# Context K/V inside the first layernorm, transposes drawn forward in the last four units, and 1/rms applied from PSUM

## The chip, the cores and the metric

The kernel runs on one core of one Trainium2 chip. The metric is the device time of one execution in microseconds; the median of three runs of the kernel before is 1655.86 us (1653.18 to 1657.88).

## What is computed

Two layers of gated cross attention and gated feed-forward over x (4 batches, 256 rows, 512 columns, fp32) and a context of 64 rows a batch:

```python
x = x + tanh(g_xattn[0]) * L0_xattn(layernorm(x), ctx, Wq, Wk, Wv, Wo)   # keys: x rows and context rows, 32 heads, 4 KV heads
x = x + tanh(g_ffn[0])   * L0_ffn(layernorm(x), Wg, Wu, Wd, ag, au, ad)  # inner 1376
x = x + tanh(g_xattn[1]) * L1_xattn(layernorm(x), ctx, mask, ...)        # keys: context only, 32 heads, 8 KV heads
x = x + tanh(g_ffn[1])   * L1_ffn(layernorm(x), W_gate, W_up, W_down)    # inner 1792
# in L1_xattn: q = rmsnorm(q), k = rmsnorm(k); attn = softmax(q k^T * scale + mask)
```

## The kernel before, in words

Every fp32 operand of a product is split into a part rounded to fp32r ("hi", a copy on ScalarE) and the rest ("lo", a subtraction on VectorE, or on GpSimd for weights), and a product is three passes, hi*hi, hi*lo and lo*hi (`project`, L435). No scheduler is at work: each engine's queue is written out by hand, and the five queues meet only in counted semaphores. So the order of the calls in each engine's function is the order of its work, and an instruction that waits holds all that stand behind it.

**Start.** `block.sync` (L342) issues the DMAs: eight tiles of x (L345), K and V weights of head 0 (L339), the context (L348), then the weight ring (L351). VectorE takes statistics (`ve_ln_stats`, L379), GpSimd makes 1/std (`po_ln`, L390), VectorE normalises (`ve_ln_norm`, L395), TensorE transposes (`pe_ln`, L403), ScalarE and VectorE split into xT_hi and xT_lo (L410, L416). GpSimd's queue is all four 1/std, then the lo parts of the K/V weights (`po_wkv`, L895) and of the context (L883), then of the q and o weights. TensorE's queue is all four batches' transposes, then K of context, rows half 0, rows half 1, then V of the same (`pe_attn0`, L605), then q.

**Layer 0's attention** runs KV head by KV head (g, four of them), 16 units each: a unit is one batch and two heads. In unit i (`pe_unit0`, L566; `ac_unit0`, L718; `ve_unit0`, L824) TensorE transposes the probabilities of unit i (`pe_pT`, three steps, L491), projects q four units ahead (`pe_q`), multiplies by V (`pe_pv`), makes the scores of unit i+2 (`pe_scores`) and multiplies by Wo (`pe_wo`). ScalarE makes pT_hi (L716), oT_hi, qT_hi and the exponentials (`ac_exp`, L665); VectorE makes pT_lo (L818, L821), gain (L789), oT_lo (L834), the row maxima (L783) and the additions to x (L811). Steps 0 and 1 of the transposes write bank_t0 and bank_t1, step 2 bank_t0 again, so it waits for VectorE's reading of step 0 (L506). In the last KV head no q is left to project from unit 12 on, and no scores from unit 14 on; units 14 and 15 carry the layernorm of the first two batches and the first gate weights' lo parts (`po_gu`, L1111).

**Layer 1's attention** is 8 KV heads of 4 units (a batch each; `pe_unit1` L1256, `ac_unit1` L1397, `ve_unit1` L1550, `po_unit1` L1649). The scores are two products side by side in PSUM: ScalarE copies one to `logit` (L1351), VectorE adds the other (`ve_log_add`, L1489) and multiplies by 1/rms of q (`ve_log_rms`, L1494), which GpSimd has made (L1624). GpSimd then adds the mask (L1630), VectorE subtracts the maximum (L1507), ScalarE takes the exponential, GpSimd normalises (L1636), TensorE transposes (`pe_p1T`, L1196). Except in the last KV head, GpSimd has a weight split (L883, 128x1024) between 1/rms and the mask in units 0, 1 and 2 of four.

```python
def ve_log_rms(ve, j, i):
    n = j * UNITS1 + i + 1
    ve.wait_ge(b_add, n)
    ve.wait_ge(b_rms, n)
    ve.tensor_tensor(logit[:, :, :], logit[:, :, :], wide(q_rms[:, :], CTX), ALU.mult).then_inc(b_log, 1)
```

Of the kernel before, what the change touches and what calls it, by code (L numbers as in the profile page):

```python
# [60 lines left out]
def flamingo_two_layers(nc, x, ctxT, mask, g_xattn, g_ffn, wq0, wk0, wv0, wo0, wg0T, wu0T, wd0T,  # L61
# [12 lines left out]
    with ctx:  # L74
# [411 lines left out]

        def pT_chunk(i, j, c):

            return prob[:, i % 2, j, c * P:(c + 1) * P]

        def pe_pT(pe, g, i, step, last):  # L491
# [13 lines left out]
            if step == 2:  # L505
                pe.wait_ge(a_tlo, per_g(3 * UNITS0, g) + 3 * i + 1)  # L506
            for j in range(4):
                mm = pe.transpose(pT_bank[step][:, j * P:(j + 1) * P], pT_chunk(i, j, c), ident[:, :])  # L508
# [37 lines left out]
        kv_bank = (bank_a, bank_s[1], bank_o)  # L546
# [19 lines left out]
        def pe_unit0(pe, g, i, last):  # L566

            ahead = not (last and i + 2 >= UNITS0)
            blk = not (last and i + QLEAD >= UNITS0)
            pe_pT(pe, g, i, 0, last)  # L570
            pe_pT(pe, g, i, 1, last)
            if blk:
# [10 lines left out]
            if blk:  # L583
                pe_q(pe, g, i + QLEAD, 1)
            if ahead:
                pe_scores(pe, g, i + 2, 0)
                pe_scores(pe, g, i + 2, 1)
            pe_wo(pe, g, i, 0)
            if ahead:
                pe_scores(pe, g, i + 2, 2)  # L590
                pe_scores(pe, g, i + 2, 3)
            if not last:
# [12 lines left out]
        def pe_attn0(pe):  # L605

            pe.wait_ge(a_wkv_lo, 1)
            pe.wait_ge(s_clo, 1)
            for n in KV_ORDER:
                if n < 2:  # L610
                    pe.wait_ge(l_lo, NT * (n + 1) // 2)
                pe_k(pe, kv_bank[n], n)
            for step, n in enumerate(KV_ORDER):
                pe.wait_ge(a_klo, step + 1)
                pe_vT(pe, kv_bank[n], n)
            pe.wait_ge(a_vTc, 2)
# [1201 lines left out]
```

## Time and profile before

| what | value |
| --- | --- |
| median of three runs | 1655.86 us (1653.18 to 1657.88) |
| profiled execution, its own time | 1656.82 us |
| its span, first to last instruction | 1655.0 us |
| TensorE busy, loading weights | 1584.6 us (96%), 1350.6 us (82%) |
| VectorE, ScalarE, GpSimd busy | 1112.0 us (67%), 794.0 us (48%), 449.5 us (27%) |
| mean granted TensorE clock | 0.986 |

The stages stand at about 0 to 58 us (start), 58 to 793 us (layer 0 attention), 793 to about 1000 us (feed-forward), about 1000 to 1492 us (layer 1 attention) and on to the end (feed-forward). Times in the rows are microseconds, those called "ns" nanoseconds. A row of the timeline is: start, duration, engine, line, operation, written tile, read tiles, shape; a bracket is the idle time of that engine just before, and what ended it. Consecutive short instructions overlap a little, so the next one starts earlier than the duration says. PE is TensorE's matmuls, DVE is VectorE, ACT ScalarE, POOL GpSimd, SPq the queue that issues DMAs.

### The profile page before, as it was taken

The numbers are of one execution on the slowest core, as the hardware profiler recorded it, in microseconds if no ns is written. First come the engines' busy times: TensorE is split into PE (matmuls) and PEld (weight loads), VectorE is DVE, ScalarE is ACT, GpSimd is POOL, SyncE is SP. The second block draws the span as 40 slices with busy tenths as digits, with TensorE's granted clock in tenths as the row PEclk, the third lists the DMA queues.
The fourth block names the chain that finished last, engine by engine and source line by source line (L and its number), as shares of the span: only waits on it lengthen the run. The fifth ranks groups of instructions, "written<-read, shape, count | busy, mean of one in ns | idle before, by whom it ended". The sixth has DMA issues, their size and how long they took to land.

```text
span 1655.0 us, 25129 instructions
## 1 busy us (share of the span) xinstructions
PE 1584.6 (96%) x8824; PEld 1350.6 (82%) x8824; DVE 1112.0 (67%) x1882; ACT 794.0 (48%) x1578; POOL 449.5 (27%) x313
## 2 busy tenths in 40 slices
PE   6999999999999999998999998999999999989998
PEld 5788878888788888886787887898898888877887
DVE  5677667766677667778515247888888888884232
ACT  3455444545455445554433334555554554535443
POOL 3021111211121111111344443544544454420000
PEclk8999999999999999999999997999999999999999
DMA  6000100000000000000233331111111110002232
GB/s 186 1 27 26 39 28 27 27 27 26 15 26 26 27 26 26 20 14 7 77 95 96 108 96 39 51 38 38 51 38 38 51 51 19 16 10 61 67 76 82
DMA packets 102481, 74.46 MB, mean 45 GB/s; under 512 B 33904, under 2 KB 89200, under 8 KB 102384
## 3 DMA queue, kind: packets, MB, share of 16 engines
q1 hardware_dynamic: 102384, 73.23, 15.1%
q8 instruction: 53, 0.87, 0.2%
q14 instruction: 44, 0.36, 0.1%
HBM read 71.12 MB, written 2.10 MB: 44 GB/s over the span
## 4 chain that ended last, share of the span: by engine, by line
PE 48%; issue 29%; DVE 12%; POOL 8%; ACT 2%; DMA 0%; DVEq 0%; POOLq 0%; SPq 0%; ACTq 0%
PE bank_a L440 11%; PE bank_s L440 7%; PE bank_t L979 5%; PE bank_o L440 5%; PE bank_s L482 3%; PE bank_b L535 3%; PE bank_t L535 3%; PE bank_t L508 2%; POOL q_rms L1624 2%; POOL wq_lo L883 2%; DVE vw_lo L1520 2%; PE bank_b L979 1%; PE bank_t L1228 1%; DVE q1T_lo L1468 1%; DVE x_sb L1526 1%
## 5 line engine op out<-in xcount | busy, mean ns | idle before, releaser
L902 POOL TENSOR_TENSOR prob<-prob,ones 128x256 f32<-128x256 f32 x64 | 39.3, 615 | 624.7 <-ACT prob L670 624.7
L670 ACT ACTIVATE prob<-bank_s,nmax 128x320 f32<-128x320 f32 x256 | 133.1, 525 | 127.8 <-DVE nmax L783 127.8
L440 PE MATMUL bank_a<-xT_hi,wq_hi 128*128 128x512 f32 (+1 forms) x512 | 180.8, 353 | 1.1 <-DVE qT_lo L793 1.1
L440 PE MATMUL bank_a<-xT_hi,wq_lo 128*128 128x512 f32 (+1 forms) x512 | 174.4, 341 | 0.0
L440 PE MATMUL bank_a<-xT_lo,wq_hi 128*128 128x512 f32 (+1 forms) x512 | 173.8, 339 | 0.0
L716 ACT ACTIVATE pT_hi<-bank_t 128x512 fp32r<-128x512 f32 x192 | 108.2, 597 | 117.9 <-PE bank_t L508 113.0
L783 DVE TENSOR_REDUCE nmax<-bank_s 128x1 f32<-128x320 f32 x256 | 115.7, 486 | 32.1 <-PE bank_s L482 32.1
L508 PE MATMUL bank_t<-ident,prob 128*128 128x128 f32 x768 | 106.9, 276 | 12.6 <-DVE pT_hi L821 6.8
L508 PEld LDWEIGHTS bank_t<-ident,prob 128*128 128x128 f32 x768 | 91.3, 141 | 33.4 <-DVE pT_hi L821 10.7
L811 DVE SCALAR_TENSOR_TENSOR x_sb<-bank_b,gain,x_sb 128x512 f32<-128x512 f32 x128 | 95.2, 744 | 20.4 <-PE bank_b L535 20.4
L440 PEld LDWEIGHTS bank_a<-xT_hi,wq_lo 128*128 128x128 f32 x512 | 96.9, 189 | 12.1
L440 PEld LDWEIGHTS bank_a<-xT_lo,wq_hi 128*128 128x128 f32 x512 | 97.2, 190 | 9.7
L818 DVE TENSOR_TENSOR pT_lo<-bank_t,pT_hi 128x512 fp32r<-128x512 f32 x128 | 88.6, 692 | 23.7 <-ACT pT_hi L716 21.8
L440 PEld LDWEIGHTS bank_a<-xT_hi,wq_hi 128*128 128x128 f32 x512 | 97.2, 190 | 8.4 <-DVE qT_lo L793 1.6
L834 DVE TENSOR_TENSOR oT_lo<-bank_o,oT_hi 128x512 fp32r<-128x512 f32 x64 | 44.3, 692 | 76.8 <-ACT oT_hi L734 76.8
L811 DVE SCALAR_TENSOR_TENSOR x_sb<-bank_t,gain,x_sb 128x512 f32<-128x512 f32 x128 | 95.1, 743 | 0.0
L1520 DVE TENSOR_TENSOR vw_lo<-bank_t,vw_hi 64x512 fp32r<-64x512 f32 x128 | 87.5, 684 | 2.6 <-ACT vw_hi L1343 0.6
L1624 POOL TENSOR_TENSOR q_rms<-q_var,neg_half 128x8 f32<-128x8 f32 x32 | 53.4, 1668 | 120.8 <-DVE q_var L1485 120.8
L1035 ACT ACTIVATE h_hi<-h 128x512 fp32r<-128x512 f32 x50 | 31.6, 632 | 109.7 <-DVE h L1065 57.6
L482 PE MATMUL bank_s<-k_hi,qT_hi 128*128 128x320 f32 x256 | 78.8, 308 | 1.7 <-ACT prob L670 1.7
L1343 ACT ACTIVATE vw_hi<-bank_t 64x512 fp32r<-64x512 f32 x128 | 75.4, 589 | 10.2 <-PE bank_t L1217 8.2
L440 PE MATMUL bank_s<-xT_hi,gu_hi 128*128 128x512 f32 x200 | 79.3, 396 | 0.0
(238 smaller groups left out, 4765.9 us busy)
## 6 DMA issues: line engine op xcount, KB each, us to landing
stage<-in_wq SPq DMA_DIRECT2D x16, 512.0 KB, 3.7
stage<-in_wo SPq DMA_DIRECT2D x16, 512.0 KB, 3.3
stage<-in_wq1T SPq DMA_DIRECT2D x16, 512.0 KB, 3.6
stage<-in_wo1T SPq DMA_DIRECT2D x16, 512.0 KB, 3.6
stage<-in_wg0T SPq DMA_DIRECT2D x22, 256.0 KB, 2.9
stage<-in_wu0T SPq DMA_DIRECT2D x22, 256.0 KB, 3.3
stage<-in_wd0T SPq DMA_DIRECT2D x22, 256.0 KB, 3.4
stage<-in_wg1T SPq DMA_DIRECT2D x28, 128.0 KB, 2.3
```

Source lines behind the costliest of these rows:

```text
L440: mm = pe.matmul(out_ap, a(c), b(c), start=first and c == chunks[0] and n == 0, stop=last and c == chunks[-1] and n == len(passes) - 1)
L482: mm = pe.matmul(bank_s[j % 2][:, 0:KVL0], q[:, s, q0:q0 + P], kk[:, b, :], start=n == 0, stop=n == 2)
L508: mm = pe.transpose(pT_bank[step][:, j * P:(j + 1) * P], pT_chunk(i, j, c), ident[:, :])
L535: mm = pe.matmul(wo_bank[c][:, :], o[:, q0:q0 + P], w[:, par, hh, :], start=n == 0, stop=n == 2)
L670: ac.activation(prob[:, i % 2, j, 0:KVL0], bank_s[j % 2][:, 0:KVL0], ACT.Exp, bias=nmax[:, j:j + 1], accum_out=rsum[:, i % 2, j:j + 1]).th ...
L716: ac.activation(pT_hi[:, PT_ORDER[step], :], pT_bank[step][:, :], ACT.Copy).then_inc(a_thi, 1)
L783: ve.tensor_reduce(nmax[:, j:j + 1], bank_s[j % 2][:, 0:KVL0], AX_X, ALU.max, negate=True).then_inc(a_max, 1)
L811: ve.scalar_tensor_tensor(out=x_sb[:, t, :], in0=wo_bank[c][:, :], scalar=gain[:, j:j + 1], in1=x_sb[:, t, :], op0=ALU.mult, op1=ALU.add). ...
L818: ve.tensor_tensor(pT_lo[:, c, :], bank[:, :], f32(pT_hi[:, c, :]), ALU.subtract).then_inc(a_tlo, 1)
L979: mm = pe.matmul(ffn_acc[q][:, :], t[h][:, par, q * P:(q + 1) * P], t[w][:, par, :], start=f == 0 and k == 0, stop=f == nf - 1 and k == le ...
L1520: ve.tensor_tensor(vw_lo[rows, a, b, c, :], w1_bank[rows, :], f32(vw_hi[rows, a, b, c, :]), ALU.subtract).then_inc(b_wlo, 1)
L1624: po.tensor_tensor(out_ap, in_ap, neg_half[:, 0:in_ap.shape[1]], ALU.pow).then_inc(done, 1)
```

## The change

Three parts. (1) Start: the DMAs of K, V and context weights go ahead of the last four x tiles; ScalarE splits them before any layernorm copy; GpSimd makes 1/std of batch 0 only, then both lo parts, then the other three, then waits for all of the normalisation; TensorE weaves K and V of the context, and K and V of half 0, between the transposes of the four batches. (2) In the last KV head, steps 0 and 1 of the transposes of unit i+1 are done in unit i for i = 11 to 14 (with their hi and lo parts), and step 2 goes to bank_a, which q has left free. (3) The sum of the two score parts is written back to PSUM, and the product with 1/rms reads it there; the next scores wait for that product (b_log) where they waited for the sum (b_add).

```diff
@@ block.sync
-            for t in range(NT):
+            for t in range(TB):
                 sp.dma_start(x_sb[:, t, :], x_rows[t]).then_inc(s_x[t], 16)
...
+            for t in range(TB, NT):
+                sp.dma_start(x_sb[:, t, :], x_rows[t]).then_inc(s_x[t], 16)
@@ pe_unit0
...
-            pe_pT(pe, g, i, 0, last)
-            pe_pT(pe, g, i, 1, last)
-            if blk:
+            if not (last and i >= TAIL):
+                pe_pT(pe, g, i, 0, last)
+                pe_pT(pe, g, i, 1, last)
                 pe_q(pe, g, i + QLEAD, 0)
...
+            if last and TAIL <= i < UNITS0 - 1:
+                pe_pT(pe, g, i + 1, 0, last)
             pe_wo(pe, g, i, 0)
...
+            if last and i == TAIL - 1:
+                pe_pT(pe, g, i + 1, 0, last)
+            if last and TAIL - 1 <= i < UNITS0 - 1:
+                pe_pT(pe, g, i + 1, 1, last)
@@ ac_unit0
...
+                ac_exp(ac, g, i + 2, 0)
+                ac_exp(ac, g, i + 2, 1)
+            if last and TAIL <= i < UNITS0 - 1:
+                ac_pT(ac, g, i + 1, 0, last)
+            if not (last and i + 2 >= UNITS0):
+                ac_exp(ac, g, i + 2, 2)
+                ac_exp(ac, g, i + 2, 3)
+            if last and i == TAIL - 1:
+                ac_pT(ac, g, i + 1, 0, last)
+            if last and TAIL - 1 <= i < UNITS0 - 1:
+                ac_pT(ac, g, i + 1, 1, last)
@@ ve_unit0
+            if not (last and i >= TAIL):
+                ve_pT(ve, g, i, 0, last)
+                ve_pT(ve, g, i, 1, last)
+                ve_gain(ve, g, i)
+            ve_pT(ve, g, i, 2, last)
+            if last and i >= TAIL:
+                ve_gain(ve, g, i)
...
+            if last and TAIL <= i < UNITS0 - 1:
+                ve_pT(ve, g, i + 1, 0, last)
             ve_add0(ve, g, i, 0, 0)
             ve_add0(ve, g, i, 0, 1)
...
+            if last and i == TAIL - 1:
+                ve_pT(ve, g, i + 1, 0, last)
+            if last and TAIL - 1 <= i < UNITS0 - 1:
+                ve_pT(ve, g, i + 1, 1, last)
@@ pe_attn0
+            pe_ln(pe, 0, 0, ln0_banks[0])
             pe.wait_ge(a_wkv_lo, 1)
             pe.wait_ge(s_clo, 1)
...
+            pe_k(pe, k_bank[2], 2)
+            pe_ln(pe, 0, 1, ln0_banks[1])
+            pe_vT(pe, vT_bank[2], 2)
+            pe.wait_ge(l_lo, 4)
+            pe_k(pe, k_bank[0], 0)
+            pe_ln(pe, 0, 2, ln0_banks[0])
+            pe_vT(pe, vT_bank[0], 0)
+            pe_ln(pe, 0, 3, ln0_banks[1])
+            pe.wait_ge(l_lo, NT)
+            pe_k(pe, k_bank[1], 1)
...
@@ pe_s1
                 if not first:
-                    pe.wait_ge(b_add, j * UNITS1 + i)
+                    pe.wait_ge(b_log, j * UNITS1 + i)
@@ ve_log_add
-            ve.tensor_tensor(l4, score_parts(0), l4, ALU.add).then_inc(b_add, 1)
+            ve.tensor_tensor(score_parts(0), score_parts(0), l4, ALU.add).then_inc(b_add, 1)
@@ ve_log_rms
-            ve.tensor_tensor(logit[:, :, :], logit[:, :, :], wide(q_rms[:, :], CTX), ALU.mult).then_inc(b_log, 1)
+            rms4 = q_rms[:, :].rearrange("p (c h n) -> p c h n", c=TB, n=1).broadcast_to([P, TB, GH1, CTX])
+            ve.tensor_tensor(logit[:, :, :].rearrange("p (c h) n -> p c h n", c=TB), score_parts(0), rms4,
+                             ALU.mult).then_inc(b_log, 1)
@@ gpsimd
-            for b in range(BATCH):
-                po_ln(po, 0, b)
+            po_ln(po, 0, 0)
             po_wkv(po, wkv_hi, wkv_lo, a_wkv_hi, a_wkv_lo, 1)
             po.wait_ge(s_chi, 1)
             split_lo(po, cT_lo[:, :, :], prob[:, 0, :, 0:BATCH * CTX], cT_hi[:, :, :], s_clo)
+            for b in range(1, BATCH):
+                po_ln(po, 0, b)
+            po.wait_ge(l_xn, NT)
             po_wq(po, 0, 0)
@@ scalar
+            ac_wkv(ac, 0, wkv_hi, a_wkv_hi)
+            ac.wait_ge(s_ctx, 16)
+            split_hi(ac, cT_hi[:, :, :], prob[:, 0, :, 0:BATCH * CTX], s_chi)
+            ac_ln(ac, 0, 0, ln0_banks[0])
+            ac_ln(ac, 0, 1, ln0_banks[1])
+            ac_k(ac, 0, 0, k_bank[2], 2)
+            ac_vT(ac, 0, 0, vT_bank[2], 2)
+            ac_wq(ac, 0, 0)
...
@@ vector
+            ve_ln_norm(ve, 0, 0)
+            stats(1)
+            ve_ln_lo(ve, 0, 0, ln0_banks[0])
+            ve_ln_norm(ve, 0, 1)
+            stats(2)
+            ve_ln_lo(ve, 0, 1, ln0_banks[1])
+            ve_k(ve, 0, 0, k_bank[2], 2)
+            stats(3)
+            ve_ln_norm(ve, 0, 2)
+            ve_ln_norm(ve, 0, 3)
+            ve_ln_lo(ve, 0, 2, ln0_banks[0])
...
```

## Rows read from the trace of the kernel before

**Rows 1.** Timeline of the start: ScalarE, GpSimd and VectorE

```profile
13.35 1.05 ACT L646 ACTIVATE wkv_hi<-kv_stage 128x1024 fp32r<-128x1024 f32 x1
...
15.39 2.35 POOL L883 TENSOR_TENSOR wkv_lo<-kv_stage,wkv_hi 128x1024 fp32r<-128x1024 f32 x1
...
16.44 4.07 DVE L400 TENSOR_SCALAR ln_out<-x_sb,ln_mv,ln_rstd 128x512 f32<-128x512 f32 x2
17.69 2.53 POOL L883 TENSOR_TENSOR cT_lo<-prob,cT_hi 128x1024 fp32r<-128x1024 f32 x1
```

**Rows 2.** The context's DMA (L348, issued at 5.82 us): issue to landing

```profile
DMA to landing us min/median/max: 7.1/7.1/7.1
```

**Rows 3.** Chain of waits, start: start, duration, what

```profile
21.68 2.56 PE bank_o L440 x12
...
27.89 2.80 PE bank_s L440 x12
...
40.57 0.61 ACT qT_hi L675
```

**Rows 4.** Stretches of the start: busy of PE, PEld, DVE, ACT, POOL; granted clock

```profile
15.00:20.00 5.00, 2.35 (x12) 1.59 (x12) 5.00 (x5) 2.13 (x4) 5.00 (x3) 0.57 1.09 294
...
25.00:30.00 5.00, 5.00 (x21) 4.03 (x20) 1.85 (x3) 1.11 (x4) 5.00 (x3) 0.90 0.48 132
```

**Rows 5.** Timeline of TensorE from unit 12 of the last KV head

```profile
749.64 1.04 PE L508 MATMUL bank_t<-ident,prob 128*128 128x128 f32 x8
...
755.68 0.47 PE L535 MATMUL bank_b<-wo_hi,oT_hi 128*128 128x512 f32 x1 [0.58 <-issue]
...
793.02 0.40 PE L440 MATMUL bank_s<-xT_hi,gu_hi 128*128 128x512 f32 x1
```

**Rows 6.** Timeline of VectorE, ScalarE and GpSimd in the same units

```profile
755.49 0.88 DVE L783 TENSOR_REDUCE nmax<-bank_s 128x1 f32<-128x320 f32 x2
...
756.94 0.20 ACT L670 ACTIVATION_READ_ACCUMULATOR prob<-bank_s,nmax 128x1 f32 x1
...
771.53 0.17 DVE L387 TENSOR_SCALAR ln_var<-ln_mv 128x2 f32<-128x2 f32 x1
...
772.45 2.38 POOL L883 TENSOR_TENSOR gu_lo<-stage,gu_hi 128x1024 fp32r<-128x1024 f32 x1
...
772.46 0.69 DVE L818 TENSOR_TENSOR pT_lo<-bank_t,pT_hi 128x512 fp32r<-128x512 f32 x1
...
773.27 1.58 DVE L789 TENSOR_SCALAR gain<-rinv,tg 128x4 f32<-128x4 f32 x1
...
776.96 0.69 DVE L834 TENSOR_TENSOR oT_lo<-bank_o,oT_hi 128x512 fp32r<-128x512 f32 x1 [0.61 <-ACT oT_hi L734]
...
783.66 0.17 DVE L387 TENSOR_SCALAR ln_var<-ln_mv 128x2 f32<-128x2 f32 x1
```

**Rows 7.** Stretches of the last units: busy of PE, PEld, DVE, ACT, POOL; granted clock

```profile
774.00:777.00 3.00, 3.00 (x11) 2.08 (x10) 2.39 (x5) 0.60 (x1) 0.83 (x1) 0.51 0.33 79
```

**Rows 8.** Instructions by line: the product with 1/rms, whole span

```profile
L1498 DVE TENSOR_TENSOR logit<-logit,q_rms 128x512 f32<-128x512 f32 x32 | 64.3, 2010 | 22.1 <-POOL q_rms L1624 22.1
```

**Rows 9.** Timeline of unit 2 of one KV head of layer 1

```profile
1238.46 2.39 POOL L883 TENSOR_TENSOR wq_lo<-stage,wq_hi 128x1024 fp32r<-128x1024 f32 x1
...
1238.60 2.81 DVE L1498 TENSOR_TENSOR logit<-logit,q_rms 128x512 f32<-128x512 f32 x1 [0.66 <-POOL q_rms L1624]
...
1241.48 1.28 POOL L1630 TENSOR_TENSOR logit<-logit,mask_sb 128x512 f32<-128x512 f32 x1 [0.63 <-DVE logit L1498]
1242.72 2.40 POOL L883 TENSOR_TENSOR wo_lo<-stage,wo_hi 128x1024 fp32r<-128x1024 f32 x1
...
1244.52 1.15 DVE L1507 TENSOR_TENSOR logit<-logit,mx 128x512 f32<-128x512 f32 x1
```

**Rows 10.** What TensorE waited for, 1030 to 1470 us: total, times, longest

```profile
PE bank_t L1228 <- DVE x_sb L1526: 5.8, 13, 0.6
PE bank_t L1201 <- POOL prob1n L1636: 4.8, 7, 0.7
```

More of the change, by code:

```diff
@@ L485, in flamingo_two_layers, with pT_bank_of @@
         PT_ORDER = (2, 0, 1)
+        TAIL = UNITS0 - QLEAD
+        def pT_bank_of(i, step, last):
+            return bank_a if last and i >= TAIL and step == 2 else pT_bank[step]
         def pT_chunk(i, j, c):
@@ L712, in ac_wkv, with ac_pT @@
             split_hi(ac, dst[:, :, :, :], kv_stage[:, :, :, :], done)
-        def ac_pT(ac, g, i, step):
+        def ac_pT(ac, g, i, step, last):
             ac.wait_ge(a_t, per_g(3 * UNITS0, g) + 3 * i + step + 1)
-            ac.activation(pT_hi[:, PT_ORDER[step], :], pT_bank[step][:, :], ACT.Copy).then_inc(a_thi, 1)
+            ac.activation(pT_hi[:, PT_ORDER[step], :], pT_bank_of(i, step, last)[:, :], ACT.Copy).then_inc(a_thi, 1)
         def ac_unit0(ac, g, i, last):
-            ahead = not (last and i + 2 >= UNITS0)
-            blk = not (last and i + QLEAD >= UNITS0)
             p = i // 4
-            ac_pT(ac, g, i, 0)
-            ac_pT(ac, g, i, 1)
-            ac_pT(ac, g, i, 2)
+            if not (last and i >= TAIL):
+                ac_pT(ac, g, i, 0, last)
+                ac_pT(ac, g, i, 1, last)
+            ac_pT(ac, g, i, 2, last)
             if i % 4 == 1 and not (last and p + 1 >= PAIRS0):
@@ L741, in ac_unit0 @@
                     ac_gu(ac, 0, 1, 1, 0, 0)
-            if blk:
+            if not (last and i >= TAIL):
                 ac_q(ac, g, i + QLEAD)
-            if ahead:
-                for j in range(4):
-                    ac_exp(ac, g, i + 2, j)
+            if not (last and i + 2 >= UNITS0):
+                ac_exp(ac, g, i + 2, 0)
+                ac_exp(ac, g, i + 2, 1)
+            if last and TAIL <= i < UNITS0 - 1:
+                ac_pT(ac, g, i + 1, 0, last)
+            if not (last and i + 2 >= UNITS0):
+                ac_exp(ac, g, i + 2, 2)
[4 more added lines that the diff above has]
+                ac_pT(ac, g, i + 1, 1, last)
             if not last:
@@ L812, in ve_add0, with ve_pT @@
                                     in1=x_sb[:, t, :], op0=ALU.mult, op1=ALU.add).then_inc(a_acc, 1)
-        def ve_pT(ve, g, i, step):
-            c, bank = PT_ORDER[step], pT_bank[step]
+        def ve_pT(ve, g, i, step, last):
+            c, bank = PT_ORDER[step], pT_bank_of(i, step, last)
             ve.wait_ge(a_thi, per_g(3 * UNITS0, g) + 3 * i + step + 1)
@@ L824, in ve_unit0 @@
         def ve_unit0(ve, g, i, last):
[L825 to L830 removed]
+            if not (last and i >= TAIL):
+                ve_pT(ve, g, i, 0, last)
+                ve_pT(ve, g, i, 1, last)
+                ve_gain(ve, g, i)
+            ve_pT(ve, g, i, 2, last)
+            if last and i >= TAIL:
+                ve_gain(ve, g, i)
             if last and i >= 14:
@@ L857, in ve_attn0 @@
         def ve_attn0(ve):
-            for step, n in enumerate(KV_ORDER):
-                ve_k(ve, 0, step, kv_bank[n], n)
+            ve_k(ve, 0, 2, k_bank[1], 1)
             ve_q(ve, 0, 0)
@@ L1719, in _ @@
                 ac.sem_inc(f["h"], 2)
-            ac_ln(ac, 0, 0, ln0_banks[0])
-            ac_ln(ac, 0, 1, ln0_banks[1])
             ac_wkv(ac, 0, wkv_hi, a_wkv_hi)
```

61 lines of the change are left out of this document (19 added, 42 removed).

## Prediction

> **What bounds the kernel now.** I read the page first: TensorE is busy almost throughout, so a change pays only where TensorE stands idle, and a busy VectorE matters only where TensorE waits for it. Then the timelines and waits of the three places touched.
>
> *Start.* ScalarE splits the K/V weights only after two batches of layernorm copies, GpSimd's two lo parts follow, and meanwhile two normalisations that take 1.0 us elsewhere take 4.07: they end 0.3 us after GpSimd's last split [rows 1]. The first products of K/V run from 21.3 to 24.2 us and q's first block is done at 40.57 [rows 3]. TensorE's clock falls at about 15.6 us, after a stretch of short bursts, and is back at 25.8 [rows 4].
>
> *Last units of layer 0.* With no q left to project, unit 12 runs from 749.64 [rows 5] to 759.39, 9.75 us; TensorE waits about 1.0 us before step 2 and 0.58 before Wo [rows 5]. Units 14 and 15 take 12 us each with the layernorm inside (the two variances stand at 771.53 and 783.66 [rows 6]); feed-forward starts at 793.02 [rows 5].
>
> *Layer 1.* The product with 1/rms takes 2.8 us where a GpSimd split runs beside it, with both its inputs in SBUF [rows 9]; of 32, 20 are held so, and (64.3 - 20 x 2.8) / 12 = 0.69 is the rest's price [rows 8]. An addition to x stands behind it on VectorE, and TensorE's second product into the same bank waits for that: 5.8 us in 13 waits; seven more waits, 4.8 us, are for the normalised probabilities [rows 10].
>
> **Part 1, the start.** The instructions are the same in number; only their order and the order of eight DMA issues change. The context now goes out four issues earlier, at about 4 us, and four x tiles' bytes (1 MB of the 3 MB landed by 12.9 us) no longer stand before it: before it landed at 5.82 + 7.1 = 12.9 [rows 2], now at about 10.3; the K/V weights at about 8.7. ScalarE splits the weights at 8.7 to 9.8 and the context at 10.3 to 11.4 (1.05 each), GpSimd follows with 2.35 and 2.53 [rows 1]: done at 14.7. The price: GpSimd is in order, so 1/std of batch 1 comes behind both, at 15.6, and batch 1 is normalised at 16.6. TensorE does K of the context from 14.7 (2.56 at the low clock), batch 1's transposes, V of the context, and K of half 0 at 20.7, when batch 1's xT_lo is there; statistics of batch 3 wait behind k_lo, so batches 2 and 3 are normalised by 24.4, without the 3 us of holding, since GpSimd now waits for l_xn. Batch 2's transposes, V of half 0 and batch 3's transposes (0.9 each set of eight, 2.8 a product [rows 3]) end at 28.1; TensorE then stands 1.5 us for batch 3's hi and lo, and K, V of half 1 and q end at 29.6 + 3 x 2.8 = 38.0. Against 40.5: -2.5 us. The q weights' lo part starts after l_xn (24.4) and takes 2.4, as that shape's splits do [rows 1]: ready at 26.8, needed at 35.2: nothing, under the cover of 8 us of products. Bounds: -4 if the clock is high from 14.7, +0.5 if it stays low through K and V of half 0 (24 products more at about 0.2 more each eat it). The refills of the ring wait on those lo parts and are needed a unit later: nothing.
>
> **Part 2, the last four units.** TensorE's waits fall, but the queues of ScalarE and VectorE decide. VectorE has the step-0 lo part (0.69) ahead of the additions; its hi part stands on ScalarE behind two exponentials, which end 756.94 + 0.20 = 757.14, or 1.65 after the pair of maxima starts [rows 6]; the hi part takes 0.6 more (a copy of this shape [rows 3]). VectorE is free 0.8 after that start, so it waits 1.4 to 1.45 us, twice a unit, with the additions to x and the next unit's last lo part queued behind. VectorE's unit is then: three lo parts 1.8, gain 0.5, wait for oT_hi 0.7, oT_lo 0.6, four maxima 1.7, four additions 2.6, two waits 2.9: 10.8 us against 9.75. Walking the queues: unit 12's product with V ends 0.3 late, unit 13's 1.4 late. Batch 0's statistics now come behind two lo parts and two waits that used to follow or not to be: its variance comes at 776.6, +5.1. From there some comes back. gain and the normalisation are held by GpSimd's gu_lo as before (gain took 1.58 and ended with it, while a lo part read from PSUM beside it took 0.69 [rows 6]); but step 2's lo part is now ahead of gain, so oT_lo starts 4.2 after the variance instead of 5.4 (776.96 - 771.53). Unit 14 then carries unit 15's two lo parts, the first behind ScalarE's 1.05 split of gate weights: second variance 12.5 later instead of 12.1. Unit 15 needs 8.5 to the feed-forward instead of 9.4. Sum: +5.1 + 0.4 - 0.9 = +4.6; with the accumulator read partly overlapped, +4.4. To that TensorE's clock: it was at its lower level (0.51) for 3.4 us after a 2.3 us idle [rows 7], and now has longer gaps around 774 to 777 and 778 to 780. Transposes and Wo at half speed lie on the path only in part; I take +1.0, bounds 0 and +3.8 (one more low stretch of 6.6 us as at 15.6 to 25.8, half of it lost). Part 2: +5.4, bounds +4 and +8. Step 2 in bank_a frees step 2 from step 0's lo part; that is TensorE's 1.0 us, already in the walk, and pays nothing while VectorE is last.
>
> **Part 3, 1/rms from PSUM.** Product: 2.8 becomes 0.69, since operations with one PSUM input run at 0.69 beside a GpSimd split [rows 6]. The addition to x then ends well before TensorE asks: the 5.8 us go, with some 0.15 of restart for each of 13: -7.7. The other waits: GpSimd's own split ends at 1240.85, so the mask comes 0.6 earlier (1240.9 for 1241.48), the next split too, and the subtraction of the maximum, all SBUF, is still held by it [rows 9]: 0.57 gained, of which 0.45 is eaten as TensorE arrives earlier: 7 x 0.13 = -0.9. Sum -8.5. The sum written to PSUM: no row has VectorE writing PSUM; I take 0.69, the row of a PSUM read. It could be 0.1 cheaper or, twice the time, 0.7 dearer, 32 times; VectorE idles about 0.7 before the product anyway, 0.66 for 1/rms [rows 9], so 0 on the path, at worst +1. The wait on b_log: TensorE waited for the normalised probabilities of that same unit first, which come after b_log: nothing; behind it stand the scores, and no one gains a delay. Bounds -11 and -5.
>
> The Trainium skill, page "VectorE: DVE Perf Modes", section on the TRN2 errata, charges a PSUM source 62 cycles more than an SBUF one, an estimate of 0.065 us each and 2 us of VectorE for 32 products. By it the sum would lose at most 0.3 us, as VectorE is rarely last; the rows here show 0.69 for both kinds, and I go by them.
>
> **Sum.** 1656.82 (the profiled execution, span 1655.0 and 1.8 around it) - 2.5 + 5.4 - 8.5 = 1651.2; it stood 1.0 above the median, so 1650.3 for the median, -5.6 us or -0.34%. About 0.3% (5 us) is what can be told from no change here.
>
> **Rivals.** (a) *The hold stays.* The product still reads 1/rms from SBUF and writes SBUF. If that is enough for GpSimd's split to hold it at 2.8 us in the 20 units, part 3 gives 0: -2.5 + 5.4 = +2.9, 1658.8, slower; with the worse clock 1661.6. It decides from a mean above 2 us. Against: lo parts with just these operands run at 0.69 [rows 6]. 0.12. (b) *The tail gains.* If hi parts slip between the exponentials without holding VectorE, TensorE's waits of these units go, about 1.5 us a unit: part 2 -4 to -6, 1641. For: 2.3 us idles. Against: in-order queues. 0.12. (c) *Part 1 does nothing, or the clock stays low.* K/V move forward but batch 1's 1/std behind both splits, at the low clock, eats it; or the clock falls again in the tail: -5.6 plus 2.5 to 5, about 1654, no change. For: TensorE has only one batch's bursts before 14.7, and [rows 4]. 0.26. (d) My forecast, 1648 to 1653: 0.50.
>
> **How the numbers follow.** Faster by over 0.3% (under 1650.9): a little over half of (d), all of (b), a little of (c) by a larger part 3: 0.46. Slower (over 1660.8): the upper half of (a) and the worst clock: 0.08. The rest 0.46. The range of 8 in 10 takes in (d), (c), the lower part of (a) and the upper edge of (b): 1644 to 1659.
>
> **What would show it.** Right: q's first block done near 38 us with transposes woven between products; VectorE idle for ScalarE's pT_hi twice in each of units 12 and 13; feed-forward's first product some 1 to 5 us later in the trace than now shifted by part 1 (793.0 - 2.5 + 5.4 = about 796); the product with 1/rms at 0.69 in all 32, and the x_sb waits of layer 1 gone. Wrong: feed-forward starting before 791; the product's mean above 2 us; waits of TensorE in 1030 to 1470 still near 10 us.

## The result and the profile after

The changed kernel took 1646.16 us in the median of nine runs (1644.47 to 1649.68), the kernel before 1653.48 us in nine runs beside them: a ratio of 0.9957, 95% interval 0.9947 to 0.9966, so 7.1 us or 0.43% faster (7.3 us as a difference of the medians). The profiled execution has a span of 1647.8 us and a time of 1649.68 us; it is the longest of the nine, and the profiled one of the kernel before (1656.82 us) is also above its median, so the two traces compare like with like.

One statement ahead of this has to be put right first. `TB` is 2 here (the rows of a batch over 128), so K, V and the context stand ahead of the last *six* x tiles in the queue, not of the last four; the section on the change and the prediction both read it as four. e8_four_x_tiles below runs the order that they describe.

**The start.** The timeline of the kernel after from 7 us on, ScalarE, GpSimd and VectorE (start, duration, engine, line, operation, operands, and in brackets the idle time before it and who ended that):

```profile
7.70 1.06 ACT L667 ACTIVATE wkv_hi<-kv_stage 128x1024 fp32r<-128x1024 f32 x1 [5.48 <-DMA kv_stage<-in_wv]
8.84 2.35 POOL L914 TENSOR_TENSOR wkv_lo<-kv_stage,wkv_hi 128x1024 fp32r<-128x1024 f32 x1 [2.54 <-ACT wkv_hi L667]
9.85 1.37 DVE L384 BATCH_NORM_STATS2 ln_stats<-x_sb 128x6 f32<-128x512 f32 x2 [2.51 <-DMA x_sb<-in_x]
11.14 2.34 POOL L914 TENSOR_TENSOR cT_lo<-prob,cT_hi 128x1024 fp32r<-128x1024 f32 x1
11.47 2.04 DVE L389 TENSOR_SCALAR ln_var<-ln_mv 128x2 f32<-128x2 f32 x1
13.63 0.55 PE L442 MATMUL bank_o<-cT_hi,wkv_hi 128*128 128x256 f32 x1 [4.66 <-POOL cT_lo L914]
21.46 2.14 DVE L402 TENSOR_SCALAR ln_out<-x_sb,ln_mv,ln_rstd 128x512 f32<-128x512 f32 x4
28.95 0.50 PE L442 MATMUL bank_s<-xT_hi,wkv_hi 128*128 128x512 f32 x1 [1.57 <-DVE xT_lo L421]
37.65 0.60 ACT L696 ACTIVATE qT_hi<-bank_a 128x512 fp32r<-128x512 f32 x1 [2.20 <-PE bank_a L442]
```

GpSimd has both splits done at 13.5 where they ended near 20.2 before [rows 1], TensorE starts K of the context on them at once, the four last normalisations run unheld (2.14 for four), and q's first block is done at 37.65, when ScalarE starts to copy it, against 40.57 [rows 3]. What is held now is smaller: a VectorE operation on 128x2 elements that takes 0.17 elsewhere takes 2.04, until GpSimd's split ends (11.47 + 2.04 = 13.51, the split 11.14 + 2.34 = 13.48).

**The last four units.** VectorE in units 12 to 15:

```profile
754.54 0.69 DVE L846 TENSOR_TENSOR pT_hi<-bank_t,pT_hi 64x512 fp32r<-64x512 f32 x1 [1.29 <-ACT pT_hi L737]
758.76 0.69 DVE L843 TENSOR_TENSOR pT_lo<-bank_t,pT_hi 128x512 fp32r<-128x512 f32 x1 [1.29 <-ACT pT_hi L737]
765.37 0.69 DVE L846 TENSOR_TENSOR pT_hi<-bank_t,pT_hi 64x512 fp32r<-64x512 f32 x1 [1.28 <-ACT pT_hi L737]
769.58 0.69 DVE L843 TENSOR_TENSOR pT_lo<-bank_t,pT_hi 128x512 fp32r<-128x512 f32 x1 [1.28 <-ACT pT_hi L737]
773.03 0.17 DVE L389 TENSOR_SCALAR ln_var<-ln_mv 128x2 f32<-128x2 f32 x1
773.91 2.40 DVE L814 TENSOR_SCALAR gain<-rinv,tg 128x4 f32<-128x4 f32 x1
776.23 0.99 DVE L402 TENSOR_SCALAR ln_out<-x_sb,ln_mv,ln_rstd 128x512 f32<-128x512 f32 x2
786.45 0.17 DVE L389 TENSOR_SCALAR ln_var<-ln_mv 128x2 f32<-128x2 f32 x1
787.33 2.40 DVE L814 TENSOR_SCALAR gain<-rinv,tg 128x4 f32<-128x4 f32 x1
```

Twice in each of units 12 and 13 VectorE stands 1.29 us for ScalarE's copy. The two variances come at 773.03 and 786.45 (771.53 and 783.66 before [rows 6]), and each is followed by a product of 128x4 elements that takes 2.40 us. TensorE's granted clock in the same place, by windows (window, its length, busy us and instructions of TensorE, clock, DMA share, GB/s):

```profile
764.00:774.00 10.00, 6.75 (x33) 0.96 0.00 0
774.00:784.00 10.00, 7.00 (x30) 0.70 0.07 26
784.00:794.00 10.00, 6.37 (x27) 0.83 0.18 52
```

The kernel before in the same three windows:

```profile
764.00:774.00 10.00, 7.16 (x40) 0.98 0.01 2
774.00:784.00 10.00, 7.74 (x34) 0.85 0.11 26
784.00:794.00 10.00, 7.97 (x37) 1.00 0.18 54
```

In both low stretches the eight transposes of the layernorm take 1.94 us, where the kernel before has 1.44 and 1.06; at the full clock they take 1.06, as e7_split_later has them at 783.31. Right before each set TensorE has stood idle, 2.27 us for the first and 2.56 for the second. The feed-forward's first product comes at 796.04, 3.0 us later than before [rows 5] although the loop had arrived at these units 3.5 us earlier: the tail costs 6.5 us.

**Layer 2.** Groups by line (operands, shape and count | busy us, mean ns of one | idle time before them), and TensorE's waits from 1030 to 1462 us (us in total, times, longest):

```profile
L1530 DVE TENSOR_TENSOR logit<-bank_s,q_rms 128x512 f32<-128x512 f32 x32 | 22.1, 692 | 21.9 <-POOL q_rms L1657 21.9
L1523 DVE TENSOR_TENSOR bank_s<-bank_s,logit 128x512 f32<-128x512 f32 x32 | 22.4, 700 | 14.9 <-ACT logit L1382 14.9
L1540 DVE TENSOR_TENSOR logit<-logit,mx 128x512 f32<-128x512 f32 x32 | 32.3, 1008 | 1.1
L1536 DVE TENSOR_REDUCE mx<-logit 128x8 f32<-128x512 f32 x32 | 21.9, 684 | 8.2 <-POOL logit L1663 7.9
```

```profile
PE bank_t L1232 <- POOL prob1n L1669: 4.4, 7, 0.6
PE bank_s L1213 <- DVE q1T_lo L1499: 3.5, 22, 0.2
```

The product takes 0.69 us in all 32 places instead of 2.01 in the mean [rows 8], the sum written to PSUM 0.70, and the thirteen waits for x_sb are gone [rows 10]; the seven for the normalised probabilities remain. The split of the K/V weights that opens each KV head stands at 1206.02 and 1264.69: 58.7 us a head, 60.25 before (1206.80 to 1267.05). The maximum (`mx`) now waits 8.2 us for GpSimd's mask, and part of the hold has moved to the subtraction of the maximum, 1.01 us in the mean against 0.79. The same two lines in the kernel before:

```profile
L1507 DVE TENSOR_TENSOR logit<-logit,mx 128x512 f32<-128x512 f32 x32 | 25.3, 790 | 1.1
L1503 DVE TENSOR_REDUCE mx<-logit 128x8 f32<-128x512 f32 x32 | 21.8, 682 | 0.9 <-POOL logit L1630 0.4
```

In both kernels 25 of the 32 subtractions take 0.69; the other 7 take about 1.14 before and 2.13 after.

### The profile page after: what moved, and what is told of

Same layout as the page of the kernel before. It is cut to its first block, busy times and chain, and to the rows that moved or that the text cites. A ratio compares the mean times of both kernels' runs of the same rounds, so it can differ in the third digit from the quotient of the medians.

```text
span 1647.8 us, 25128 instructions
## 1 busy us (share of the span) xinstructions
PE 1581.9 (96%) x8824; PEld 1350.9 (82%) x8824; DVE 1079.4 (66%) x1882; ACT 792.5 (48%) x1578; POOL 447.8 (27%) x313
## 4 chain that ended last, share of the span: by engine, by line
PE 56%; issue 23%; DVE 9%; POOL 8%; ACT 3%; DMA 0%; POOLq 0%; SPq 0%; DVEq 0%; ACTq 0%
PE bank_a L442 13%; PE bank_s L442 7%; PE bank_o L442 5%; PE bank_t L1010 5%; PE bank_t L1259 3%; POOL wq_lo L914 3%; PE bank_b L442 3%; PE bank_s L484 3%; PE bank_b L546 2%; PE bank_t L519 2%; PE bank_t L546 2%; PE bank_s L1213 2%; PE bank_t L1248 2%; PE bank_b L1010 1%; DVE q1T_lo L1499 1%
```

## Experiments

Each was timed beside the kernel before on one chip, 4 to 9 executions of the variant: e1 to e4 as one group, e5 to e8 as the second, e9 to e11 as the third, e12 alone. Gains are differences of medians from the kernel before of the same group, and a comparison across groups goes by these gains.

**e1_start, e2_tail, e3_rms and e4_no_tail: the parts alone, and all but the tail.** e1 is the kernel before with only this part of the change (in full in the diff above):

```diff
@@ sync, pe_attn0, ac_attn0, ve_attn0, and the first lines of each engine's block
+            for t in range(TB, NT):
+                sp.dma_start(x_sb[:, t, :], x_rows[t]).then_inc(s_x[t], 16)
...
+            pe_ln(pe, 0, 0, ln0_banks[0])
             pe.wait_ge(a_wkv_lo, 1)
```

> The kernel before with the change of the start alone (two x tiles ahead of K, V and the context in the queue, K/V of the context during the first layernorm); the tail and layer 2 stay as before. My theory: about 3 us faster (-0.2%), 1652 against 1655 of the kernel before on a chip like that of the profiles: q block 0's high part near 37.7 instead of 40.6 us, and the first two feed-forward matmuls of layer 1 near 790 instead of 793. Rival 1, the start brings nothing on its own and what the trace of the changed kernel shows there is an offset of the whole program: 0 within 1 us. Rival 2, a further 0.5 us is won in the unchanged loop: -3.5, with the distance from q block 0 to the last KV head's start 0.5 us shorter than before.

e2 has only what hangs on `TAIL`:

```diff
@@ pe_pT, pe_unit0, ac_unit0, ve_unit0
+        TAIL = UNITS0 - QLEAD
...
+            if last and TAIL <= i < UNITS0 - 1:
+                ac_pT(ac, g, i + 1, 0, last)
```

> The kernel before with the change of the last four units alone. My theory: slower by 6 to 6.5 us (+0.4%), the feed-forward's first matmul near 799.5 instead of 793.0, because VectorE waits four times 1.3 us for ScalarE's copy of the transposes, which stands behind two exponentials in ScalarE's order, and because the second layernorm's start comes later by what that costs. Rival, the tail by itself is no slower and the 6.5 us that the changed kernel loses there come from the other two parts (an earlier start that meets a later DMA, a different clock phase): 0 to +2 us.

e3 has only the three places of layer 2:

```diff
@@ pe_s1, ve_log_add, ve_log_rms
-                    pe.wait_ge(b_add, j * UNITS1 + i)
+                    pe.wait_ge(b_log, j * UNITS1 + i)
...
-            ve.tensor_tensor(l4, score_parts(0), l4, ALU.add).then_inc(b_add, 1)
+            ve.tensor_tensor(score_parts(0), score_parts(0), l4, ALU.add).then_inc(b_add, 1)
```

> The kernel before with the change in layer 2 alone (sum written to PSUM, product with 1/rms from there, the next scores behind the product). My theory: faster by 10 us (-0.6%), the product 0.69 us each of 32 instead of 2.01, the KV head's period 58.7 instead of 60.25 us, waits of TensorE for x_sb gone. Rival 1, half of it was a matter of how the heads fall against the DMAs after a longer first stage: -5 us. Rival 2, the product is held by GpSimd's split whatever its operands: 0, or +1 by the later scores.

e4 is the sum of e1's and e3's diffs.

> The changed kernel without the change of the last four units, that is the start and layer 2 alone. If the three parts add up: 13 us faster than the kernel before (-0.8%), so 6 us faster than the changed kernel, feed-forward of layer 1 from 790 us. Rival, the clock takes back what the shorter tail gives, or the parts share a cover: within 2 us of the changed kernel, -7 to -9.

| | median, us | before, us | ratio (95%) | gain, us |
|---|---|---|---|---|
| e1_start | 1650.63 | 1654.15 | 0.9976 (0.9965 to 0.9986) | 3.5 |
| e2_tail | 1660.61 | 1654.15 | 1.0040 (1.0027 to 1.0054) | -6.5 |
| e3_rms | 1641.89 | 1654.15 | 0.9927 (0.9913 to 0.9940) | 12.3 |
| e4_no_tail | 1639.86 | 1654.15 | 0.9903 (0.9888 to 0.9919) | 14.3 |

The theories for the three parts and their sum hold (e3 and e4 gained 2.3 and 1.3 us more than they gave), and no effect of one part on another shows beyond the intervals: the tail alone is slower by 6.5 us, and taking it out of the changed kernel gains 7.2 (14.3 against 7.1). The parts' sum is 9.3 us, the change's own gain 7.1, within their intervals. Layer 2 alone gives 12.3, its interval 9.9 to 14.4; six heads of its trace take 352.9 us instead of 361.8, so 9 to 10 us are seen in the heads. The stage in front of them, from the feed-forward's first product to the first split, took 232.7 us in three profiled executions (before, e1, after) and 230.4 to 231.0 in nine others, with no line of it changed. TensorE's granted clock goes with it: in the two stretches from 201 to 207 and from 207 to 213 us behind that first product it is 0.61 to 0.64 and 0.51 to 0.53 in the three at 232.7, 0.72 and 1.00 in six at 230.8 to 231.0 (e2, e3, e5, e6, e8, e11), and 1.00 and 1.00 in three at 230.4 (e4, e7, e10). One comparison of two executions carries that much chance. So does the start: q's first block was done at 40.57, 38.91, 39.29 and 40.64 us in four executions with the old start and at 35.98 to 37.65 in nine with the new one. Of the old ones the two late ones (before, e9) have the clock at 0.50 from 18 to 24 us; in the two early ones (e2, e3) the products of 256 columns change from 0.21 us apart to the full pace at about 23.

**e5_hi_first: ScalarE's copies ahead of the exponentials.** Against the changed kernel:

```diff
@@ ac_unit0
+            if last and TAIL <= i < UNITS0 - 1:
+                ac_pT(ac, g, i + 1, 0, last)
             if not (last and i + 2 >= UNITS0):
                 ac_exp(ac, g, i + 2, 0)
                 ac_exp(ac, g, i + 2, 1)
-            if last and TAIL <= i < UNITS0 - 1:
-                ac_pT(ac, g, i + 1, 0, last)
...
```

The second copy goes ahead of exponentials 2 and 3 in the same way.

> The changed kernel with ScalarE's copies of the next unit's transposes ahead of the exponentials in the last four units; VectorE's order stays. My theory (VectorE's wait for the copy behind two exponentials costs the tail its time): the waits of 1.29 us at 754.5, 758.8, 765.4 and 769.6 shrink to 0.3 or less, the first statistics' aggregate comes 4 us earlier (769 instead of 773) and the feed-forward starts near 792 instead of 796: 4 us faster than the changed kernel, 11 us (-0.7%) against the kernel before. Rival 1, TensorE's order (the projection and scores that wait for the additions) sets the pace of those units: no more than 1 us. Rival 2, the exponentials are then the late ones, and the pairs' duplicate on GpSimd and the later transposes wait for them: 0 or slower.

1641.94 us against 1653.82 (0.9925, 0.9912 to 0.9938): 11.9 us below the kernel before, 4.8 more than the change. VectorE in the same places:

```profile
756.46 0.70 DVE L846 TENSOR_TENSOR pT_hi<-bank_t,pT_hi 64x512 fp32r<-64x512 f32 x1
759.32 0.69 DVE L843 TENSOR_TENSOR pT_lo<-bank_t,pT_hi 128x512 fp32r<-128x512 f32 x1
762.77 0.17 DVE L389 TENSOR_SCALAR ln_var<-ln_mv 128x2 f32<-128x2 f32 x1
763.65 2.40 DVE L814 TENSOR_SCALAR gain<-rinv,tg 128x4 f32<-128x4 f32 x1
```

The four waits for pT_hi are gone (the one for oT_hi, 0.87, stays as it was), and a unit takes 8.2 us (gain at 745.61 and 753.83) instead of 10.8. The order of ScalarE's queue was the cause, not the transposes. The hold of 2.40 is still there. The feed-forward came at 785.5, well ahead of the 792 expected, but only a part of that is the edit: this execution had also reached unit 11, ahead of anything the edit touches, 3.9 us sooner than the changed kernel's (gain at 734.52 against 738.42), and its time of 1637.19 us is the lowest of its kernel.

**e6_both_orders: VectorE's low parts behind the additions as well.** e5's edit and

```diff
@@ ve_unit0
-            if last and TAIL <= i < UNITS0 - 1:
-                ve_pT(ve, g, i + 1, 0, last)
             ve_add0(ve, g, i, 0, 0)
             ve_add0(ve, g, i, 0, 1)
+            if last and TAIL <= i < UNITS0 - 1:
+                ve_pT(ve, g, i + 1, 0, last)
```

with the second low part behind the second pair of additions.

> As e5_hi_first, and VectorE's low parts of the next unit stand behind the additions they were put ahead of, in the last four units. My theory: the additions are the chain's members (the projection waits for them, and so do the statistics), the low parts are not until the next unit's last product; so this is the fastest tail with the transposes drawn forward: another 1 to 2 us below e5_hi_first. Rival: the low parts become what the product of probabilities and V waits for, and it is 1 to 3 us slower than e5_hi_first.

1642.30 us (0.9928, 0.9916 to 0.9941): the theory missed. The times don't part it from e5, and in the trace the rival is right: a unit takes 9.0 us instead of 8.2, VectorE now waits 0.27 for the projection before the first pair of additions in each of the two units, and TensorE's product with V waits 5.0 us in all for the low parts from unit 12 on, where in e5 it was 2.7. The change's own order on VectorE was the better one.

**e7_split_later: GpSimd's feed-forward splits behind the normalisation.** Against the changed kernel:

```diff
@@ po_unit0
                 po_ln(po, 1, i - 14)
+                po.wait_ge(l_xn, NT + 2 * (i - 14) + 2)
                 po_gu(po, i - 14, i - 14)
```

> The changed kernel with one wait added on GpSimd: its splits of the feed-forward's first two weight tiles, in units 14 and 15, wait for the layernorm's normalisation on VectorE. My theory (a VectorE operation whose operands are all in SBUF is held while GpSimd splits): the gain's product at 773.9 and 787.3 takes 0.23 instead of 2.40 us, the normalisation starts 2 us earlier each time, and the feed-forward starts 4 us earlier, at 792: 4 us faster than the changed kernel, 11 us (-0.7%) against the kernel before. Rival 1, the hold is put down to the wrong engine, and the 2.40 us stay: 0. Rival 2, it goes, but the low parts of the weights then come too late for the feed-forward, or the clock takes it back: within 1.5 us.

1641.89 us (0.9928, 0.9914 to 0.9941): 11.9 us below the kernel before, as the theory has it. Its timeline, with the split now behind the normalisation:

```profile
770.36 0.17 DVE L389 TENSOR_SCALAR ln_var<-ln_mv 128x2 f32<-128x2 f32 x1
771.24 0.23 DVE L814 TENSOR_SCALAR gain<-rinv,tg 128x4 f32<-128x4 f32 x1
771.38 1.00 DVE L402 TENSOR_SCALAR ln_out<-x_sb,ln_mv,ln_rstd 128x512 f32<-128x512 f32 x2
772.46 2.36 POOL L914 TENSOR_TENSOR gu_lo<-stage,gu_hi 128x1024 fp32r<-128x1024 f32 x1 [1.15 <-DVE ln_out L402]
783.31 1.06 PE L409 MATMUL bank_s<-ident,ln_out 128*128 128x128 f32 x8 [0.39 <-DVE ln_out L402]
```

Same instructions, same operands, 2.40 becomes 0.23: the split beside it was the price. The second variance follows 11.2 us behind the first instead of 13.4, the feed-forward 6.5 behind that instead of 9.6, and the second set of transposes runs at the full clock. TensorE's idle time before a set is 0.4 us instead of 2.3 and 2.6. So the 4.8 us (11.9 against 7.1) are the hold together with what the clock gave back.

**e8_four_x_tiles: the queue order that the prediction had read.** Against the changed kernel:

```diff
@@ sync
-            for t in range(TB):
+            for t in range(2 * TB):
...
-            for t in range(TB, NT):
+            for t in range(2 * TB, NT):
```

> The changed kernel with four x tiles ahead of K, V and the context in the queue instead of two. The prediction read the queue's order as this one. If the low parts' time (GpSimd's splits behind K and V's arrival) sets the start: K and V land 0.9 us later, the splits end 0.9 later, at most 0.9 us slower than the changed kernel. If the second pair of x tiles is what is late (statistics of x2 only from 9.85 us): up to 1 us faster. Theory: within 0.5 us of the changed kernel, since the two trade.

1647.40 us (0.9961, 0.9948 to 0.9974): 6.4 us below the kernel before where the change is 7.1 below. The second pair's statistics start at 7.45 instead of 9.85, K and V are issued 0.9 us later. In the one trace q's first block is done at 38.44, later than in all nine executions with two tiles ahead (35.98 to 37.65), which goes with the 0.9 us; the times can't resolve a difference of that size. So the misreading of the queue is worth less than can be told from the times.

**e9_mask_first: the kernel before with GpSimd's mask ahead of its split.**

```diff
@@ po_unit1
                 po_pow(po, q_rms[:, :], q_var[:, :], b_rms, b_var, j * UNITS1 + i + 2)
+            if next1:
+                po_log_mask(po, j, i + 1)
             if not last:
...
-            if next1:
-                po_log_mask(po, j, i + 1)
```

> The kernel before with one change of order on GpSimd in layer 2: the addition of the mask ahead of the weight split in each unit, where the split stood first and ran beside VectorE's product with 1/rms. The product keeps its operands, all in SBUF, and nothing else changes. My theory (the product took 2.8 us because the split ran beside it, not because of what it computes): the product takes 0.69 us in nearly all of the 31 units of the loop, the waits of TensorE for x_sb go, and most of the gain of the change in layer 2 is there, 8 to 12 us faster than the kernel before, without PSUM in it. Rival 1, the operands are what counts (an all-SBUF product with a broadcast factor takes 2.8 us in itself): 0. Rival 2, the product is free but the split now stands between mask and the normalised probabilities, holds the subtraction of the maximum (0.69 up to 2.1 us) and delays TensorE's transposes: 0 to -6 us.

1636.23 us against 1653.92 (0.9890, 0.9875 to 0.9905): 17.7 us faster (15.7 to 20.7), with no operand changed. Groups by line:

```profile
L1498 DVE TENSOR_TENSOR logit<-logit,q_rms 128x512 f32<-128x512 f32 x32 | 22.2, 693 | 22.1 <-POOL q_rms L1624 22.1
L1503 DVE TENSOR_REDUCE mx<-logit 128x8 f32<-128x512 f32 x32 | 21.8, 681 | 0.6
L1507 DVE TENSOR_TENSOR logit<-logit,mx 128x512 f32<-128x512 f32 x32 | 30.7, 959 | 1.1
```

and GpSimd and VectorE where a KV head begins:

```profile
1022.45 0.69 DVE L1498 TENSOR_TENSOR logit<-logit,q_rms 128x512 f32<-128x512 f32 x1
1023.23 1.29 POOL L1630 TENSOR_TENSOR logit<-logit,mask_sb 128x512 f32<-128x512 f32 x1 [1.11 <-DVE logit L1498]
1024.47 2.39 POOL L883 TENSOR_TENSOR wkv_lo<-kv_stage,wkv_hi 128x1024 fp32r<-128x1024 f32 x1
1026.34 0.69 DVE L1503 TENSOR_REDUCE mx<-logit 128x8 f32<-128x512 f32 x1
```

The same all-SBUF product that took 2.8 us in 20 of 32 places [rows 8, 9] takes 0.69 in all of them, so the split beside it was the whole of the excess, and rival 1 is out. The gain went beyond the theory's 8 to 12 us. By the rows the rest of it is the mask, though no run moves the mask alone: with the split first, the mask waits for the split even when its input is long there (in the changed kernel the product ends at 1029.1 and the mask starts at 1031.06, as the split ends). Now it follows the product at once, the maximum waits 0.6 us in all instead of 8.2 in the changed kernel, and of TensorE's waits in 1030 to 1450 only this is left:

```profile
PE bank_s L1182 <- DVE q1T_lo L1468: 3.5, 22, 0.2
```

A KV head takes 57.8 us, 0.9 less than with the product from PSUM: over six and a half heads 5.6 us, which is about what parts e9 from e3. Against the kernel before it is 2.45 us a head, so some 16 of the 17.7 us are seen in the heads. Rival 2 is right in one part: 13 of the 32 subtractions of the maximum are now held, at 1.17 or 1.55 us, and the gain is there all the same.

**e10_hi_and_later and e11_no_tail_later: the tail with both cures, and without the transposes drawn forward.** e10 is e5's and e7's edits together; e11 is e4_no_tail with e7's.

> The changed kernel with both cures of its tail: ScalarE's copies ahead of the exponentials (e5_hi_first) and GpSimd's two feed-forward splits behind the normalisation (e7_split_later). If the two costs lie one behind the other on VectorE's chain, as I think, they add: 9.6 us faster than the changed kernel, 16.7 us (-1.0%) against the kernel before, feed-forward from 784 us. Rival, the granted clock, 0.70 to 0.88 in windows of that tail, takes part of it back, or TensorE's own work (8.4 us busy of 10) is reached: no more than 7 us below the changed kernel, -12 to -14 against before.

> The changed kernel without the change of the last four units (as e4_no_tail), and GpSimd's two feed-forward splits behind the normalisation. Theory: the hold costs here too, 1.4 us of the gain's product and what the normalisation has behind it, twice: 3 us faster than e4_no_tail, so 17 us (-1.0%) against the kernel before, and within 1 us of e10_hi_and_later, so that the transposes drawn forward are worth nothing even in their better order. Rival, with the copies in the right order the drawn-forward transposes pay, and this is 3 us or more slower than e10_hi_and_later.

e10: 1634.98 us against 1653.92 (0.9891, 0.9876 to 0.9906), 18.9 us faster: the two costs add, and somewhat more. e11: 1639.93 us (0.9917, 0.9904 to 0.9931), 14.0 us faster, where 17 were expected; the hold of the gain goes (0.23 instead of 1.60), but the time stays that of e4 within the intervals. There the hold was mostly covered: variances at 766.48 and 778.52 are 12.04 apart, exactly as in e4. Only behind the second one does it show, where the feed-forward comes 8.4 us later in e11 and 9.3 in e4, the clock at 1.00 in both: about 1 us of the 3 expected. The rival that I gave e11 is right instead: in its better order the transposes drawn forward are worth 5.0 us (e10 against e11, same group; both have the splits moved).

Worked out from the traces, us:

| | gain of unit 12 to first variance | to the second | to the feed-forward |
|---|---|---|---|
| after | 22.4 | 13.4 | 9.6 |
| e5_hi_first | 17.2 | 13.2 | 9.5 |
| e6_both_orders | 18.6 | 13.7 | 9.9 |
| e7_split_later | 22.4 | 11.2 | 6.5 |
| e10_hi_and_later | 17.2 | 10.4 | 6.5 |

**e12_best: the best version.** The changed start, e10's tail, e9's order on GpSimd; the product with 1/rms and the scores' wait as before:

```diff
@@ against the changed kernel: ac_unit0 as in e5, po_unit0 as in e7, po_unit1 as in e9, and
-                    pe.wait_ge(b_log, j * UNITS1 + i)
+                    pe.wait_ge(b_add, j * UNITS1 + i)
...
-            ve.tensor_tensor(score_parts(0), score_parts(0), l4, ALU.add).then_inc(b_add, 1)
+            ve.tensor_tensor(l4, score_parts(0), l4, ALU.add).then_inc(b_add, 1)
```

> The version that the runs so far point to: the changed start; the transposes drawn forward with ScalarE's copies ahead of the exponentials and the feed-forward splits behind the normalisation (as e10_hi_and_later); and in layer 2 the mask ahead of the split (as e9_mask_first) in place of the detour through PSUM, which is undone. If the three parts add up, start -3.5, tail -4.6 (e10_hi_and_later against e4_no_tail) and layer 2 -17.7: 25.8 us (-1.6%) against the kernel before, 1628 us, the KV head's period 57.8 us, feed-forward of layer 1 from 783 us. Rival, the parts that came out of three calls share a cover or a clock: -20 to -23 us.

1627.02 us against 1654.58 (0.9841, 0.9827 to 0.9856): 27.6 us faster by the medians, 26 by the ratio. The parts add up (25.8 us were expected). The granted clock is 1.00 in all four windows of the tail, and the feed-forward starts at 780.20:

```profile
764.00:774.00 10.00, 7.55 (x40) 5.71 (x40) 8.94 (x20) 4.31 (x7) 2.68 (x3) 1.00 0.10 26
774.00:784.00 10.00, 8.48 (x38) 6.34 (x39) 6.40 (x12) 4.29 (x6) 4.33 (x3) 1.00 0.19 54
```

(busy us and instructions of TensorE, its weight loads, VectorE, ScalarE and GpSimd, then clock, DMA share and GB/s).

## Why the prediction was right, and where its steps were off

The prediction was 1650.3 us or -0.34%, with 1648 to 1653 as its likeliest case (d); measured were 1646.16 us or -0.43%. The range of 1644 to 1659 holds the median, which lies below 1648. Of the 4.1 us between forecast and median 2.4 are the starting point: the forecast took off from 1655.86 us for the kernel before, which stood at 1653.48 beside the changed one. The rest is smaller than the errors of the terms, because these had opposite signs: the tail cost about 1 us more than the sum had it, layer 2 gained about 2 us more or, by e3, 4. That they offset each other is luck. In its own steps:

- **Start, -2.5 (bounds -4 and +0.5).** Measured -2.9 in the one pair of traces, whose old start is one of the two with the late clock, and -3.5 in e1_start (interval -5.8 to -2.3). The products woven between the transposes, the gap of 1.57 us before K of half 1 and q's block at 38.0 (37.65) are as foretold. Two errors on the way offset each other: GpSimd was done at 13.5 and not at 14.7, since the queue's order was misread, and batch 1's transposes took 1.91 us and not 0.9, since TensorE was still at its lower level.
- **Tail, walk of the queues, +4.6.** Its first half was exact: the first variance was to come 5.1 us later, and came 773.03 - 771.53 + 3.46 (the lead at that point) = 5.0 later, by waits of 1.29 us where 1.4 to 1.45 were foretold. e5 shows the mechanism by removing it. The second half missed: between the variances 12.5 were foretold and 13.4 taken, behind them 8.5 and 9.6.
- **Tail, clock, +1.0 (bounds 0 and +3.8).** This term was too small. oT_lo started 4.11 us behind the variance as foretold (4.2), so the walk's order was right. The 2.0 us too much go with the low clock, by an estimate from e10_hi_and_later: it took 10.4 and 6.5 with the clock at 1.00 and no hold, and the hold's 2.40 - 0.23 = 2.17 added to each gives 12.6 and 8.7, which is the walk's 12.5 and 8.5 and not the measured 13.4 and 9.6. The tail measured 6.5 in the trace and 6.5 in e2_tail, foretold 5.4. The upper bound's "6.6 us as at 15.6 to 25.8" does not fit its own row, for that stretch lasts 10.2 us.
- **Tail, what was taken as given.** The hold of gain by GpSimd's split was named, but carried over "as before". Before, the hold hid mostly behind other waits (e11: removing it from that order moves neither variance, and gives about 1 us behind the second); with pT_lo ahead of gain it lies on the path, and e7 prices it, clock included, at 4.8 us. The sum was nearly right because both orders were walked with the hold in; that the hold could be taken out by moving one split was not seen.
- **Layer 2, -8.5 (bounds -11 and -5).** The mechanism was right in each line: 0.69 us in all 32, the x_sb waits gone, the sum written to PSUM at 0.70 for the 0.69 taken, prob1n's waits little changed (4.4 for 4.8), the subtraction still held. The size was off: -10.2 by the traces (this stage's lead grows from -3.0 us at the first layer's feed-forward to +7.1 at the second's, 1491.21 against 1484.07), -12.3 in e3_rms. The term that was mis-sized is the -7.7 for the waits on x_sb. It gives a head 1.2 us, and the waits for prob1n another 0.1; a head gained 1.58, of which 0.91 between its first and second product with 1/rms and 0.66 between its third and fourth, the two stretches that had held a wait for x_sb, of 0.60 and 0.30 us. So the restart behind such a wait, taken as 0.15, comes out at about 0.3 (0.91 - 0.60; 0.66 - 0.30 - 0.1), an estimate from these rows, and 13 times the missing 0.15 are the 1.7 to 2 us; no run measures it by itself.
- **The rule on PSUM sources.** The product in e3_rms takes 692 ns from PSUM, in e9_mask_first 693 from SBUF. By the Trainium skill, page "VectorE: DVE Perf Modes", section on the TRN2 errata, the first should be the longer by an estimated 0.065 us; the rows don't show it for this shape, and the measurement decides.
- **The rivals.** (a) The hold stays: out, no product above 0.70. (b) The tail gains: out for this order, but true for the one in e10_hi_and_later. The case for it in the text, TensorE's idle, was sound, and the case against, in-order queues, was a matter of where ScalarE's copy stands. (c) Part 1 pays nothing: out by e1.

What the traces say of the spread in unchanged code: it goes with the granted clock. The stage before layer 2's loop is told above. In layer 0's loop, from q's first block to the gain of unit 11, three executions took 698.3 to 698.5 us, seven 699.2 to 699.9 and four 700.8 to 701.3; in windows 200 to 300 and 400 to 500 us the first three read 1.00 and 1.00, the seven 0.98 in one, the four 0.98 in both. The kernel before and the changed one are both among the four, so the 0.5 us between them is no more than such spread. What stays open is why one execution's clock falls where another's of the same code does not.

## What to carry to other kernels

When a VectorE operation takes three or ten times its usual time, look at what GpSimd runs beside it before touching its operands: putting the split one place later in GpSimd's queue (e9) gave 17.7 us where the detour through PSUM gave 12.3, and by the rows that is because it freed the mask too. Work drawn forward for one engine must be put at its place in every in-order queue that serves it: the same transposes cost 6.5 us behind two exponentials and gained 5.0 ahead of them, with the split out of the way. And price each part of a change by itself: here two good parts hid one that cost nearly as much as the whole change gained. Before pricing an edit from one pair of traces, compare the granted clock in the stages that the edit does not touch.

## What the runs showed of the hardware that was not expected

- The hold takes no account of size. A VectorE product on 128x4 elements in SBUF took 2.40 us beside GpSimd's split and 0.23 without it; one on 128x2 took 2.04 instead of 0.17. Operations with one PSUM input took 0.69 beside the same splits. The Trainium skill, page "SBUF — State Buffer", section "Who interferes with whom", says that VectorE and GpSimd share a port pair that is locked for a whole instruction, and that VectorE needs it in a 2-port perf mode or when both its inputs are in SBUF (against a GpSimd instruction that reads SBUF). The rows agree: free at 0.69 or 0.23, and otherwise until the split has ended.
- VectorE writing its result to PSUM with one input there took 700 ns, to SBUF 692.
- At the start the row of the granted clock reads 1.00 for 15 to 20 us, while the products of K of the context, from 13.63 us, follow each other by 0.21 us (0.12 from 19.0 on, for products of the same size), and the transposes at 16.33 take 1.91 us, which at 22.65 take 1.03. There the durations tell the level and the row doesn't.

```profile
16.33 1.91 PE L409 MATMUL bank_s<-ident,ln_out 128*128 128x128 f32 x8
22.65 1.03 PE L409 MATMUL bank_t<-ident,ln_out 128*128 128x128 f32 x8
15.00:20.00 5.00, 5.00 (x29) 1.00 1.03 288
```
